# Splitting the experts' activations one unit later

### Which function is being tuned?

```python
probs = softmax(xf @ router_w + router_b)
tw, ti = top_k(probs, 8); tw = tw / sum(tw)
for e in range(64):                                # routed, width 64
    h = silu(xf @ W1[e] + B1[e]) @ W2[e] + B2[e]
    routed += where(ti == e, tw, 0).sum(-1)[:, None] * h
shared = sum over 2 experts of silu(xf @ sw1 + sb1) @ sw2 + sb2   # width 512
```

### Which lines change?

The step `g` (`hidden_high` on ScalarE, `hidden_low` on VectorE) of a unit is placed behind the step `h` (silu on ScalarE, `scale` on VectorE) of the next unit, and ahead of that unit's `spread`. The last unit's `g` follows when there is no next `h`. The waits, the buffers and TensorE's order stay.

```diff
             s.append(("h", k, t))
+            if n > 0:
+                s.append(("g", *order[n - 1]))
             if 0 <= r < ROUTED_BLOCKS and r not in spread:
                 spread.add(r)
                 s.append(("spread", r))
-            s.append(("g", k, t))
+        if n == UNITS:
+            s.append(("g", *order[n - 1]))
         if n >= LAG:
             k, t = order[n - LAG]
             s.append(("y", k, t))
```

### What did one profiled run look like?

The page is one execution under the profiler, slowest core; times in us unless marked ns, Lnnn a source line. Parts: engine busy times, 40 slices in busy tenths (PEclk is TensorE's granted clock), DMA queues, the critical chain, the costliest instruction groups (busy, mean ns, idle before and its releaser), DMA issues.

```text
span 522.6 us, 10988 instructions; the slowest of 8 cores (521.3 to 522.6 us)
## 1 busy us (share of the span) xinstructions
PE 498.1 (95%) x3554; PEld 423.3 (81%) x3554; DVE 360.5 (69%) x645; ACT 283.7 (54%) x512; POOL 112.0 (21%) x102
## 2 busy tenths in 40 slices
PE   4959989999999999999999999999999999999995
PEld 4757878979989899899898888888777777777784
DVE  4595677786867867858576232677777777777774
ACT  3616546456575564564758646554545545454552
POOL 4241415003040040220105011211221121122100
PEclk9969999999999999999999999999999999999999
DMA  8540060100101001200002011111111112111002
GB/s 238 136 84 0 15 75 2 47 2 4 45 2 48 2 1 47 82 1 3 1 3 82 21 31 52 40 57 47 40 43 59 41 41 56 46 41 41 0 2 80
DMA packets 14374, 21.66 MB, mean 41 GB/s; under 512 B 2800, under 2 KB 8048, under 8 KB 14320
## 3 DMA queue, kind: packets, MB, share of 16 engines
q1 hardware_dynamic: 14032, 20.38, 14.9%
q10 hardware_dynamic: 288, 0.59, 0.5%
HBM read 17.82 MB, written 1.05 MB: 36 GB/s over the span
## 4 chain that ended last, share of the span: by engine, by line
PE 60%; DVE 21%; issue 8%; ACT 7%; DMA 1%; DVEq 1%; ACTq 0%; POOL 0%; SPq 0%; POOLq 0%
PE ps L556 13%; PE ps L558 12%; PE ps L557 12%; PE ps L620 9%; DVE shared L1182 8%; DVE shared L1173 4%; PE ps L696 4%; ACT shared L941 3%; ACT mixed_h L932 2%; PE ps L648 2%; PE ps L673 2%; DVE wl L1188 2%; DMA xb<-in_x 1%; PE ps L681 1%; DVE pr L1056 1%
## 5 line engine op out<-in xcount | busy, mean ns | idle before, releaser
L952 ACT ACTIVATE wh<-shared 128x512 fp32r<-128x512 f32 x80 | 50.6, 633 | 96.5 <-DVE shared L1182 87.1
L1188 DVE TENSOR_TENSOR wl<-shared,wh 128x512 fp32r<-128x512 f32 x80 | 54.7, 683 | 61.4 <-ACT wh L952 61.4
L541 POOL TENSOR_TENSOR mixed_l<-work,mixed_h 128x512 fp32r<-128x512 f32 x40 | 51.9, 1299 | 186.3 <-ACT mixed_h L932 186.3
L1182 DVE TENSOR_TENSOR shared<-shared 128x512 f32<-128x512 f32 x64 | 60.2, 941 | 14.8 <-ACT shared L941 14.6
L556 PE MATMUL ps<-wh,mixed_h 128*128 128x512 f32 x160 | 64.5, 403 | 1.8 <-DVE wl L1188 1.5
L556 PE MATMUL ps<-xh,mixed_h 128*128 128x512 f32 x160 | 62.8, 393 | 0.0
L558 PE MATMUL ps<-wh,mixed_l 128*128 128x512 f32 x160 | 62.5, 391 | 0.0
L557 PE MATMUL ps<-wl,mixed_h 128*128 128x512 f32 x160 | 62.3, 390 | 0.0
L558 PE MATMUL ps<-xh,mixed_l 128*128 128x512 f32 x160 | 62.3, 390 | 0.0
L557 PE MATMUL ps<-xl,mixed_h 128*128 128x512 f32 x160 | 62.3, 389 | 0.0
L941 ACT ACTIVATE shared<-ps,consts 128x512 f32<-128x512 f32 x80 | 54.0, 675 | 11.3 <-PE ps L558 10.8
(11 more groups left out here) (152 smaller groups left out, 981.6 us busy)
## 6 DMA issues: line engine op xcount, KB each, us to landing
work<-in_block_w SPq DMA_DIRECT2D x40, 256.0 KB, 2.6
wst<-in_pair_w SPq DMA_DIRECT2D x7, 512.0 KB, 3.8
others<-in_x SPq DMA_DIRECT2D x2, 512.0 KB, 12.8
rows_x<-shared SPq DMA_DIRECT2D x8, 128.0 KB
rows_x<-others SPq DMA_DIRECT2D x8, 128.0 KB
out<-acc SPq DMA_DIRECT2D x4, 256.0 KB, 2.4
consts<-in_consts SPq DMA_DIRECT2D x1, 566.0 KB, 10.1
xb<-in_x SPq DMA_DIRECT2D x2, 256.0 KB, 5.5
```

Source lines behind the costliest of these rows:

```text
L541: nc.gpsimd.tensor_tensor(ffn_l[:, k % SLOTS, :], stage[:, k % SLOTS, :], ffn_h[:, k % SLOTS, :].bitcast(F32), ALU.subtract).then_inc(bloc ...
L952: nc.scalar.activation(gh[:, n % 2, :], hid[:, n % 2, :], ACT.Copy).then_inc(g_hi, 1)
L1182: nc.vector.tensor_tensor(src, src, cwb[:, r % 2, t * FT:(t + 1) * FT], ALU.mult).then_inc(hid_scaled, 1)
L1188: nc.vector.tensor_tensor(gw[:, n % 2, :], hid[:, n % 2, :], gh[:, n % 2, :].bitcast(F32), ALU.subtract).then_inc(g_ready, 1)
```

### What were the times without the change?

| what | value |
|---|---|
| time, median of 3 runs | 525.61 us (524.51 to 579.97) |
| the profiled execution: its time, its span | 524.3 us, 522.6 us |
| TensorE matmul busy | 498.1 us, 95% |
| VectorE busy | 360.5 us, 69% |
| ScalarE busy | 283.7 us, 54% |
| GpSimd busy | 112.0 us, 21% |
| granted TensorE clock, slices 4 to 40 | 9 tenths of full speed or more |
| L1182 scale, 64 instructions: least, median, most | 0.671, 0.693, 1.576 us |
| L952 high half, mean of 80 | 0.633 us; idle before them 96.5 us, 87.1 of it released by L1182 |
| L932 copy of a block's weights, in the trace of the stage | 0.62 us |
| L1173 spread, mean of 32 | 1.319 us |

### What was predicted before the run?

The prediction took a loop over ScalarE and VectorE, not nearly full TensorE, to pace the routed stage. Some 28 pairs at 0.28 us gave 7.8 us, cut to 7.3 for the tight fit: 518.0 us, range 514.5 to 523.5.

### Faster or slower?

Run time went down by 0.76%.

The kernel now takes 521.46 us (median of 7 runs; 525.51 us before in the same set). The ratio to before is 0.9924, 95% interval 0.9912 to 0.9936: about 4.0 us faster. One run of each kernel was in a slower state, at 582.03 and 579.97 us, and the ratio leaves it out. The profiled execution took 519.94 us with a span of 518.2 us on its slowest core, core 0.

The account below looks back on a forecast made before the run.

Parts of the forecast that it names:

- TensorE is not the pacemaker, and a loop over two engines is: Routed stage: TensorE nearly full, but y waits for the low half, paced by silu, scale, high half, next unit's silu.
- The high half loses its wait and nothing is added: ScalarE's queue: the high half no longer waits for this unit's scale, its input being long ready; work only moves.
- The sum: Routed stage, about 350 to 508 us: some 28 pairs of units save about 0.28 us each, 7.8 us, cut to 7.3.
- a milder clash with GpSimd's split: GpSimd's weight split meeting the new order less severely than 0.7 us per pair: it only eats the gain.
- The shared units and the attention before them give nothing: Shared units and the attention before them: the change was said to give no gain there.
- The fit: New order: y's input takes about 2.4 us from the hidden product's end, TensorE comes at about 2.55: 0.15 us spare.
- GpSimd's split as the way to slower: Split starting ahead of a low half: y 0.7 us late in 28 pairs, about 544 us; unlikely, over 2% slower 0.08.

### Why was the prediction right in its main mechanism and too high in its gain?

**The main cause of the measured gain.** Before, a round over ScalarE and VectorE set the pace of the routed stage at 5.72 us for two units (one block's two token tiles), while TensorE needs 5.44. The change brings it to 5.51 us in the 25 pairs of units in the middle of the stage, which gains 5.38 us; 1.50 us are lost at the stage's two ends. One round in the chain of waits of the kernel before, core 7 (start, length, what):

```profile
371.07 0.04 ACT wh L952
...
371.61 0.62 ACT mixed_h L932
372.23 0.58 ACT shared L941
...
372.97 1.17 DVE shared L1182
374.15 0.90 DVE shared L1173
...
375.36 0.26 DVE wl L1188
...
375.95 0.68 DVE shared L1182
...
376.77 0.04 ACT wh L952
```

ScalarE's high half (L952), the copy of the next weights (L932) and silu (L941) lead to the scale (L1182), stretched by GpSimd's weight split; spread (L1173), low half (L1188) and the second scale follow in VectorE's queue, and the next high half waits for that scale: 5.70 us. The change opens the round, as the high half no longer waits for the scale beside it: 5.51 us. It also moves the scale: the split now ends 0.2 us before the next scale starts, and every scale takes 0.69 us instead of one in two taking 1.24.

With only ScalarE's half of the change (high half after the next silu, low half where it was) the pace was 5.48 us, though the kernel took 524.17 us, for it lost 3.74 us at the start of the stage. With only VectorE's half (low half after the next scale) the round stayed closed: 5.72 us, the kernel 2.4 us slower. With the old order and the split cut to 16 of 512 columns the pace was 5.44 us and the kernel took 518.08 us, against 524.91 for the kernel before in the same set. So the old pace needed both ScalarE's wait and the stretched scale.

Not separated by a run: how much of the gain is the opened wait and how much the shorter scale, since both kernels with ScalarE's new order had scales of 0.69 us as well, but for one. Two estimates from the rows say that they don't count alike. With only ScalarE's half one scale met the split and took 1.09 us longer; the second product behind it started 0.46 us late, so 0.63 us were absorbed, more than the 0.55 us that a scale of 1.24 us adds: there the opened wait would be enough (one place only). In the whole change the low half stands behind the next scale and has 0.12 us of slack, so a scale of 1.24 us would bring the second product 0.43 us late once in two units, some 5.87 us and worse than before: there the gain rests on the scale's keeping clear of the split too.

**TensorE is not the pacemaker, and a loop over two engines is.** Right, as above. The loop was drawn as silu, scale, high half, next silu; the chain shows that for one unit in two only. For the other it runs through VectorE's queue.

**The high half loses its wait and nothing is added.** Right in the steady part: the wait, 62.5 us between 370 and 500 us before, is gone. At the ends it was not so (below).

**The sum, 28 pairs at 0.28 us, 7.8 us, less a tenth or so, 7.3 us.** This step failed, in both factors and in what was left out; 4.0 us were measured, some 55% of it. (7.3 us are 6% less than 7.8, and 525.6 less 7.3 is 518.3, not the 518.0 said.) The 521.46 us lie in the range, 514.5 to 523.5, by its width: its slow side was reasoned from a milder clash with GpSimd's split, which did not come; the terms below, which the prediction did not have, used it up.
- The pairs: the slow pace was put from 350 us on, but products stood 1.36 us apart until 363 us. The first scaled unit comes at 333 us, and until 363 us the second product's inputs are still ready in time; that lead had first to be used up. 25 pairs, not 28.
- The gain of one pair: 0.215 us, not 0.28. The change does not reach 5.44 us. Of the 1.66 us missing over the 25 pairs, 0.86 us are six steps from one product to the next of 1.46 to 1.61 us instead of 1.36, at 409 us and between 456 and 464 us, where a silu or a scale started some 0.3 us late and the slack of 0.12 us did not cover it; the rest is 0.01 to 0.03 us in many steps. Together 25 pairs gave 5.38 us.
- "The shared units and the attention before them give nothing": they cost. The second product of unit 0 starts 0.36 us later, since its high half now stands behind the next silu on ScalarE, and 0.6 us more is lost up to 363 us, 0.34 of it at one late scale at 342 us. At the end, where no hidden product covers the later halves, 0.53 us. With the old order kept in the first 24 and the last 4 units, the stage ran 0.8 to 0.9 us shorter than with the change everywhere (three cores).

5.38 less 0.97 less 0.53 is 3.88 us, by which the stage is shorter in the trace of core 0.

**The fit: the low half ready 0.15 us before TensorE comes to y.** Right: 0.12 us. That it fits by so little was seen; that a tenth would pay for it was not enough.

**GpSimd's split as the way to slower.** It was told as a danger of the new order, at 0.7 us a pair, and did not come: the split starts as the low half ends (365.40 and 365.47 us) and is over 0.2 us ahead of the next scale. What the prediction missed is that the same collision was a needed part of the old pace. By the sum of the round, 5.70 less the 0.55 us of the longer scale is 5.15 us, below TensorE's 5.44, and the run with the split cut down bore it out. The Trainium skill, SBUF — State Buffer, section "Who interferes with whom", says that a VectorE instruction with two SBUF inputs contends with a GpSimd instruction that reads SBUF, and that whichever issues first goes ahead. The traces agree: the scale that came second took 1.24 us for 0.69, and the split that came second 1.68 us for 1.29, and the one that came first kept its time. What the second lost was the overlap less some 0.14 us: 0.55 us of 0.69, and 0.39 us of 0.52.

### What carries over to other kernels?

When an in-order engine waits for a neighbour's result of the same unit, add up the whole round over both engines and compare it with the busiest engine's need; the gain is only that difference, from where the lead is used up until the end of the stage. A step moved one unit later has to be priced at both ends of the pipeline too, where nothing covers it, and in the traffic that shares its queue. Look for a stretched instruction inside the round first: here shortening it was worth more than the new order, 0.9869 of the time against 0.9924. And a new order moves instructions against each other on the engines that contend, so read from the trace which of them now comes first.

### What was not expected of the hardware?

- Who starts first wins: in the kernel before, with GpSimd's split 0.60 us ahead, the scale took 1.24 us; with only ScalarE's half of the change the scale came 0.17 us ahead and took 0.69 us, and the split 1.68 us instead of 1.29; at one place of that kernel the split was 0.05 us ahead, and the scale took 1.78 us. The same scale, without a split beside it, took 0.69 us each time. The loss can be priced from a timeline: in all of these it is the time that the two overlap in the trace, less 0.13 to 0.15 us (0.55 of 0.69, 0.39 of 0.52, 1.09 of 1.24 us), on all eight cores.
- The late starts of silu or scale by about 0.3 us come at a few places with no wait that the profile explains, and they are tied to the place rather than to chance. In the change they are the same four instructions on all eight cores: the silu of units 43 and 60, 0.82 us instead of 0.54 after the start of the last matmul before it, and the scale of units 19 and 62, 0.52 us instead of 0.17 after its silu's end. They stand 129 instructions apart in ScalarE's stream and 257 apart in VectorE's. The core's queue for instructions (q14) starts a transfer of 8 KB 0.6 to 0.8 us after the start of the first three, and 1.1 to 1.7 us after the last one's. That points at the loading of the program's code; no run here changed it, so the cause is not shown. From y41 to y43, two units that take 5.46 us in the pairs before, the change took 5.71 us, and the kernel with it in the middle units 5.74 us.
